# Expert layer in nineteen blocks of 128 token slots, with bf16 weight tables written to DRAM for two of the four experts

### What is the reference?

```python
x = x + attn(layernorm(x), ...)       # 8 x 2048 x 1024, 8 heads of 128, chunks of 64
def ffn(x, Wr, br, We1, be1, We2, be2):
    logits = jnp.einsum('blh,he->ble', x, Wr) + br
    top_expert = jnp.argmax(logits, axis=-1)
    mask = jax.nn.one_hot(top_expert, 4, dtype=x.dtype)
    for e in range(4):                # We1 (4, 1024, 4096), We2 (4, 4096, 1024)
        h1 = jax.nn.relu(jnp.einsum('blh,hf->blf', x, We1[e]) + be1[e])
        oe = jnp.einsum('blf,fh->blh', h1, We2[e]) + be2[e]
        out = out + mask[..., e:e + 1] * oe
x = x + ffn(layernorm(x), ...)
```

### Which lines change?

The slots come in 19 blocks of 128 instead of 11 of 256. A block runs all 4096 hidden features at once, through eight chunks of 2 MB, each replaced after its use for the next block. Products with We1 are 128 columns wide instead of 256, four to a PSUM bank, and the second product's banks alternate between blocks. During attention GpSimd issues 32 casting DMAs (three in each of the first chunks) that copy experts 1 and 2 to two bf16 tables in DRAM. Each chunk is gathered from these tables where the next block's expert is 1 or 2; from the fourth block on a second, casting gather from the fp32 table follows for expert 3. Whichever does not apply has indices out of bounds. Tokens are gathered up to five blocks ahead into eight buffers.

```diff
-NB = 11
-NSUB = 2 * NB
-PASSES = [(b, half) for lo in range(0, NB, 2) for half in range(2) for b in range(lo, min(lo + 2, NB))]
-NP = len(PASSES)
+NS = 19
...
     we1 = np.asarray(inputs["L0_ffn_We1"])
     d["we1t"] = np.ascontiguousarray(
-        we1.reshape(4, 8, 128, 8, 512).transpose(0, 3, 2, 1, 4).reshape(4096, 4096))
+        we1.reshape(4, 8, 128, 4, 1024).transpose(0, 3, 2, 1, 4).reshape(2048, 8192))
     we2 = np.asarray(inputs["L0_ffn_We2"])
     d["we2t"] = np.ascontiguousarray(
-        we2.reshape(4, 8, 4, 128, 1024).transpose(0, 1, 3, 2, 4).reshape(4096, 4096))
+        we2.reshape(4, 4, 8, 128, 1024).transpose(0, 1, 3, 2, 4).reshape(2048, 8192))
...
+    k.x2g = lambda b, lo=0, hi=1026: xg[:, b % 8 * 1026 + lo:b % 8 * 1026 + hi]
+    xht = bf(4096)
+    k.xhT = lambda b: xht[:, b % 4 * 1024:b % 4 * 1024 + 1024].rearrange("p (k t) -> p k t", k=KC)
...
+        for i in tables_in(n):
+            cast_weights(eng, k, dr, i)
         if n == 12:
             eng.wait_ge(k.sem.s_dt, 4)
-            for c in range(4):
+            for c in range(2):
                 first_expert(eng, k, dr, 1, c)
 
     eng.wait_ge(k.sem.s_u2v, NCH)
     eng.wait_ge(k.sem.s_rhs, 2 * NCH)
     eng.wait_ge(k.sem.s_l2x, 4 * NCH)
-    for c in range(3):
-        first_expert(eng, k, dr, 2, c)
+    first_expert(eng, k, dr, 2, 0)
     eng.wait_ge(k.sem.s_p, 2 * NCH)
-    for b in range(2):
-        for u in range(2):
-            g.memset(k.x2g(b, u), 0.0)
-    eng.drain()
-    last_token, last_weight, last_bias = eng.to_reg(2047), eng.to_reg(4095), eng.to_reg(511)
+    for b in range(3):
+        g.memset(k.x2g(b), 0.0)
+    eng.drain()
+    last_token, last_weight, last_bias = eng.to_reg(2047), eng.to_reg(2047), eng.to_reg(511)
+    last_cast = eng.to_reg(1023)
     for slot in range(3):
         eng.wait_ge(d_st(k, slot), 16 * ((18 - slot) // 3))
     eng.wait_ge(k.sem.s_idx, 1)
-    gather_tokens(nc, eng, k, dr, 0, last_token)
-    gather_tokens(nc, eng, k, dr, 1, last_token)
-    first_expert(eng, k, dr, 2, 3)
+    for b in range(3):
+        gather_tokens(nc, eng, k, dr, b, last_token)
+    for layer, c in ((1, 2), (2, 1), (1, 3)):
+        first_expert(eng, k, dr, layer, c)
     gather_bias(nc, k, dr, 0, last_bias)
-    for c in range(4, 8):
-        first_expert(eng, k, dr, 1, c)
-    for c in range(4, 8):
+    gather_bias(nc, k, dr, 1, last_bias)
+    for c in (2, 3):
         first_expert(eng, k, dr, 2, c)
-    for b in range(2, 4):
-        for u in range(2):
-            g.memset(k.x2g(b, u), 0.0)
-    eng.drain()
-    gather_bias(nc, k, dr, 1, last_bias)
-    gather_tokens(nc, eng, k, dr, 2, last_token)
-    gather_tokens(nc, eng, k, dr, 3, last_token)
-    for i, (b, half) in enumerate(PASSES):
-        w = 4 * half
+    for b in range(3, 8):
+        g.memset(k.x2g(b), 0.0)
+    eng.drain()
+    for b in range(3, 6):
+        gather_tokens(nc, eng, k, dr, b, last_token)
+    eng.wait_ge(k.sem.d_cast, 16 * 32)
+    for b in range(NS):
         for layer, c in STEPS:
-            if b + 1 < NB and layer == 1:
-                eng.wait_ge(k.sem.s_h1, 16 * i + 4 * c + 4)
-                next_weights(nc, k, k.w1f(w + c), dr["we1t"], b, w + c, last_weight, d_w1(k, w + c))
-            if b + 1 < NB and layer == 2:
-                eng.wait_ge(k.sem.s_g2f, 4 * i + c + 1)
-                next_weights(nc, k, k.w2f(w + c), dr["we2t"], b, w + c, last_weight, d_w2(k, w + c))
-            if (layer, c) == (1, 1) and i > 0 and PASSES[i - 1][1] == 1:
-                eng.wait_ge(k.sem.s_y, 4 * i)
-                scatter_tokens(nc, eng, k, out_d, PASSES[i - 1][0], last_token)
-        if half == 0 and 2 <= b < 10:
-            eng.wait_ge(k.sem.s_be2, b - 1)
-            gather_bias(nc, k, dr, b, last_bias)
-        if half == 0 and 2 <= b < NB - 2:
-            eng.wait_ge(d_y(k, b + 2), 32 * ((b - 2) // 4 + 1))
-            gather_tokens(nc, eng, k, dr, b + 2, last_token)
-        if half == 1 and b == 9:
-            eng.wait_ge(k.sem.s_be2, 9)
-            gather_bias(nc, k, dr, 10, last_bias)
-    eng.wait_ge(k.sem.s_y, 4 * NP)
-    scatter_tokens(nc, eng, k, out_d, NB - 1, last_token)
-    for slot in range(4):
-        eng.wait_ge(d_y(k, slot), 32 * ((NB + 3 - slot) // 4))
+            if layer == 1:
+                eng.wait_ge(k.sem.s_h1, 8 * b + 2 * c + 2)
+            else:
+                eng.wait_ge(k.sem.s_g2f, 4 * b + c + 1)
+            if b + 1 < NS:
+                from_table(nc, k, dr, b + 1, layer, c, last_cast)
+            if 1 < b < NS - 1 and (layer, c) != STEPS[0]:
+                last_expert(nc, eng, k, dr, b + 1, *STEPS[STEPS.index((layer, c)) - 1], last_weight)
+            if (layer, c) == (1, 1) and b > 0:
+                eng.wait_ge(k.sem.s_y, 2 * b)
+                scatter_tokens(nc, eng, k, out_d, b - 1, last_token)
+        if b + 2 < NS:
+            eng.wait_ge(k.sem.s_be2, b + 1)
+            gather_bias(nc, k, dr, b + 2, last_bias)
+        if b >= 1 and b + 5 < NS:
+            if b >= 3:
+                eng.wait_ge(d_y(k, b - 3), 16 * ((b - 3) // 8 + 1))
+            gather_tokens(nc, eng, k, dr, b + 5, last_token)
+        if 1 < b < NS - 1:
+            last_expert(nc, eng, k, dr, b + 1, *STEPS[-1], last_weight)
+    eng.wait_ge(k.sem.s_y, 2 * NS)
+    scatter_tokens(nc, eng, k, out_d, NS - 1, last_token)
+    for slot in range(8):
+        eng.wait_ge(d_y(k, slot), 16 * ((NS + 7 - slot) // 8))
 
 
...
-def next_weights(nc, k, to, table, b, c, last_weight, sem):
-    nc.gpsimd.indirect_dma_start(out=to, out_offset=None, in_=table[:], in_offset=rows_at(k.widx_u[:, b + 1, c:c + 1]),
-                                 bounds_check=last_weight, oob_is_err=False).then_inc(sem, 16)
+def tables_in(n):
+    return range(3 * n, min(3 * n + 3, 32))
+
+
+def cast_weights(eng, k, dr, i):
+    rows = slice(i // 2 * 64, i // 2 * 64 + 64)
+    to, src = (dr["w1b"], dr["we1t"]) if i % 2 == 0 else (dr["w2b"], dr["we2t"])
+    eng.dma_start(to[rows, :], src[rows.start + 512:rows.stop + 512, :]).then_inc(k.sem.d_cast, 16)
+
+
+def from_table(nc, k, dr, b, layer, c, last):
+    to, table, sem = (k.w1f(c), dr["w1b"], d_w1(k, c)) if layer == 1 else (k.w2f(c), dr["w2b"], d_w2(k, c))
+    nc.gpsimd.indirect_dma_start(out=to, out_offset=None, in_=table[:], in_offset=rows_at(k.widx_u[:, b, c:c + 1]),
+                                 bounds_check=last, oob_is_err=False).then_inc(sem, 16)
...
+def last_expert(nc, eng, k, dr, b, layer, c, last):
+    to, table, sem = (k.w1f(c), dr["we1t"], d_w1(k, c)) if layer == 1 else (k.w2f(c), dr["we2t"], d_w2(k, c))
+    eng.wait_ge(sem, 32 * (b - 1))
+    nc.gpsimd.indirect_dma_start(out=to, out_offset=None, in_=table[:], in_offset=rows_at(k.wid3_u[:, b, c:c + 1]),
+                                 bounds_check=last, oob_is_err=False).then_inc(sem, 16)
...
-    for u in range(2):
-        tensor_tokens(nc, eng, k, 0, u)
-    for i, (b, half) in enumerate(PASSES):
-        w = 4 * half
-        eng.wait_ge(k.sem.s_xT2, 2 * (b + 1))
+    tensor_tokens(nc, eng, k, 0)
+    for b in range(NS):
+        eng.wait_ge(k.sem.s_xT2, b + 1)
         for layer, c in STEPS:
             if layer == 1:
-                eng.wait_ge(d_w1(k, w + c), 16 * (b + 1))
-                for fi in range(4):
-                    j = 16 * i + 4 * c + fi
-                    if j >= 3:
-                        eng.wait_ge(k.sem.s_relu, j - 2)
+                eng.wait_ge(d_w1(k, c), weights_at(b))
+                for fi in range(8):
+                    j = 32 * b + 8 * c + fi
+                    if j % 4 == 0 and j >= 12:
+                        eng.wait_ge(k.sem.s_relu, j - 8)
                     for kc in range(KC):
-                        mm = nc.tensor.matmul(pk[j % 3][:, 0:256], k.w1(w + c)[:, kc, fi * 128:(fi + 1) * 128], k.xhT(b)[:, kc, :],
+                        mm = nc.tensor.matmul(hidden(k, j), k.w1(c)[:, kc, fi * 128:(fi + 1) * 128], k.xhT(b)[:, kc, :],
                                               start=(kc == 0), stop=(kc == KC - 1))
-                    mm.then_inc(k.sem.s_h1, 1)
+                    if j % 4 == 3:
+                        mm.then_inc(k.sem.s_h1, 1)
                 continue
-            if c == 0 and i > 0:
-                eng.wait_ge(k.sem.s_y, 4 * i)
-            if c == 0 and i == 0:
+            if c == 0 and b > 1:
+                eng.wait_ge(k.sem.s_y, 2 * b - 2)
+            if c == 0 and b <= 1:
                 eng.wait_ge(k.sem.s_idx, 1)
-            eng.wait_ge(d_w2(k, w + c), 16 * (b + 1))
-            eng.wait_ge(k.sem.s_relu, 16 * i + 4 * c + 4)
-            for fs in range(4):
-                for u in range(2):
-                    for jh in range(2):
-                        mm = nc.tensor.matmul(pk[4 + u * 2 + jh][:, 0:512], k.h1(c * 4 + fs)[:, u * 128:(u + 1) * 128],
-                                              k.w2(w + c)[:, fs, jh * 512:(jh + 1) * 512], start=(c == 0 and fs == 0), stop=(c == 3 and fs == 3))
```

(228 more changed lines are left out.)

30 lines of the change are left out of this document (11 added, 19 removed).

### What did one profiled run look like?

How to read it: one execution, slowest core, us unless ns; L and a number is a source line. 1 busy time by engine, 2 the same in 40 slices (tenths; PEclk the granted TensorE clock), 3 DMA queues, 4 the chain that set the end, 5 groups by cost and what they waited for, 6 DMA issues and landing times.

```text
span 1302.8 us, 22971 instructions; the slowest of 8 cores (1274.3 to 1302.8 us)
## 1 busy us (share of the span) xinstructions
PE 1021.3 (78%) x8204; PEld 701.6 (54%) x8204; DVE 464.2 (36%) x1105; ACT 462.1 (35%) x919; POOL 433.4 (33%) x354
## 2 busy tenths in 40 slices
PE   1624676789799599545299997989998989999995
PEld 1513453566466466433166654656565656667663
DVE  5577658556767765431011101110120011002110
ACT  4543453556477355221023322322232223223221
POOL 2013331444365373140423332323332333333400
PEclk9966796788799699768599999999999999999998
DMA  6650020011011019879400397969897979200100
GB/s 148 116 97 17 2 66 17 33 50 49 18 51 66 33 54 175 121 164 172 104 1 6 67 177 176 171 122 205 178 189 129 199 160 185 73 17 18 48 1 1
DMA packets 44845, 119.81 MB, mean 92 GB/s; under 512 B 22336, under 2 KB 23232, under 8 KB 36544
## 3 DMA queue, kind: packets, MB, share of 16 engines
q0 software_dynamic: 36816, 94.10, 39.0%
q1 hardware_dynamic: 7920, 24.23, 5.8%
HBM read 410.95 MB, written 19.94 MB: 331 GB/s over the span
## 4 chain that ended last, share of the span: by engine, by line
PE 53%; DMA 16%; DVE 11%; issue 10%; DVEq 4%; ACT 3%; POOL 2%; another core or an unknown queue 1%; ACTq 0%; POOLq 0%; SPq 0%
PE pq L940 18%; PE pq L927 16%; DMA arena<-we2t,widx_u 14%; PE pq L803 3%; PE pq L748 3%; PE pq L898 2%; DMA arena<-x 1%; DVE arena L1079 1%; DVE arena L1219 1%; PE pq L681 1%; PE pq L685 1%; DVEq L1220 1%; PE pq L682 1%; PE pq L692 1%; DVE arena L1223 1%
## 5 line engine op out<-in xcount | busy, mean ns | idle before, releaser
L927 PE MATMUL pq<-arena 128*128 128x256 bf16 x2816 | 325.6, 276 | 53.1 <-DMA arena<-we1t,widx_u 41.6
L1563 ACT ACTIVATE arena<-pq,arena 128x256 bf16<-128x256 f32 x352 | 163.7, 474 | 523.2 <-PE pq L927 497.3
L940 PE MATMUL pq<-arena 128*128 128x512 bf16 x1408 | 321.4, 383 | 25.7 <-DMA arena<-we2t,widx_u 24.5
L927 PEld LDWEIGHTS pq<-arena 128*128 128x128 bf16 x2816 | 276.9, 99 | 102.9 <-issue 57.0
L940 PEld LDWEIGHTS pq<-arena 128*128 128x128 bf16 x1408 | 137.8, 99 | 181.4 <-issue 35.2
L1069 DVE TENSOR_TENSOR arena<-pq,arena 128x512 f32<-128x512 f32 x88 | 54.6, 683 | 402.6 <-PE pq L940 402.6
L472 POOL DMA_INDIRECT arena<-we2t,widx_u x80 | 79.5, 994 | 199.7 <-PE pq L940 192.9
L472 POOL DMA_INDIRECT arena<-we1t,widx_u x80 | 83.2, 1040 | 179.7 <-PE pq L927 170.1
L498 POOL TENSOR_TENSOR arena<-arena 128x1024 bf16<-128x1024 bf16 x32 | 77.7, 2448 | 79.1 <-DVE arena L1234 79.1
L1444 DVE COPY arena<-pq 128x1024 bf16<-128x1024 bf16 x22 | 15.2, 692 | 225.8 <-PE pq L963 225.8
L803 PE MATMUL pq<-arena 128*128 128x512 bf16 x256 | 66.5, 408 | 0.9 <-ACT arena L1693 0.9
(11 more groups left out here) (222 smaller groups left out, 1331.3 us busy)
## 6 DMA issues: line engine op xcount, KB each, us to landing
arena<-x SPq DMA_DIRECT2D x29, 512.0 KB, 3.9
x2d<-arena SPq DMA_DIRECT2D x16, 513.0 KB, 6.3
arena<-we1t POOLq DMA_DIRECT2D x8, 1024.0 KB
arena<-we2t POOLq DMA_DIRECT2D x8, 1024.0 KB
arena<-wwT POOLq DMA_DIRECT2D x1, 2048.0 KB, 21.7
arena<-woT POOLq DMA_DIRECT2D x1, 2048.0 KB, 18.1
arena<-we1t,widx_u POOLq DMA_INDIRECT x80
arena<-we2t,widx_u POOLq DMA_INDIRECT x80
```

The costliest lines, as they stand in the source:

```text
L927: mm = nc.tensor.matmul(pk[j % 3][:, 0:256], k.w1(w + c)[:, kc, fi * 128:(fi + 1) * 128], k.xhT(b)[:, kc, :], start=(kc == 0), stop=(kc == ...
L940: mm = nc.tensor.matmul(pk[4 + u * 2 + jh][:, 0:512], k.h1(c * 4 + fs)[:, u * 128:(u + 1) * 128], k.w2(w + c)[:, fs, jh * 512:(jh + 1) * 5 ...
L1563: s.activation(k.h1(f), k.pk[j % 3][:, 0:256], AF.Relu, bias=k.be1g(b)[:, 16 * half + f:16 * half + f + 1]).then_inc(k.sem.s_relu, 1)
```

### How long did it take before?

| what | value |
|---|---|
| time, median of 3 | 1297.37 us (1296.84 to 1301.83) |
| the profiled execution's own time | 1304.35 us |
| its span on the slowest core, core 1 | 1302.8 us |
| PE busy, of that span | 1021.3 us (78%) |
| products with We1 (L927), with We2 (L940) | 325.6 us and 321.4 us busy |
| POOL busy | 433.4 us (33%) |
| shares of the chain that ended last | PE 53%, DMA 16%, DVE 11%, issue 10% |
| software DMA queue | 94.10 MB, 39.0% of 16 engines |

### Did it help?

The kernel now needs 11.3% more time.

| | before | after |
|---|---|---|
| ratio of the times | 1 | 1.1133 (95% interval 1.1093 to 1.1174) |
| median of all timed executions | 1298.3 us | 1487.78 us |
| profiled execution, slowest core | 1302.8 us (core 1) | 1444.1 us (core 5) |
| median span of cores 0 to 3 / 4 to 7 | 1294.9 / 1279.1 us | 1357.5 / 1437.7 us |

The forecast was 1264 us, faster.

A forecast was written before the change was run, and what follows sets the result against it. From the first expert pass on, TensorE was taken as the bound, with waits for weights. Blocks -67, switch stalls +26, casts and later start +8 gave -33 us: 1264 us, between 1225 and 1312.

The forecast's parts named there:

- forecast: 4 us: During attention: 32 MB of casts fall where the DMA share is 0.15; 4 us allowed for slowed loads and GpSimd issues.
- forecast 28.6 us: Expert blocks of 128: 256 x 0.056 + 64 x 0.216 + 0.45 us for transposes = 28.6 us, weight loads hidden.
- the 67 us saved: Expert blocks: from block 1 near 646 us, 18 blocks take 515 us, where 21 passes needed 582: 67 us less.
- forecast: 25 + 25 + 40 us in place of 64 us of stalls: Expert switches: each stalls by its transfer less about 1.75 blocks (50 us); 90 us in place of 64, +26.
- not 224: Gathers from bf16 tables: estimated near the casting transfers' best, 215 GB/s, with 75 us for 16.8 MB.
- the forecast's 90: Expert switches: 90 us for expert 3's casting transfer; also 90 us as the sum of the three stalls.
- 119 us against 79: Expert passes before the change: some 79 us lost of a 661 us span, about 15 of them tail.
- The way to slower that the forecast named: Switches: bf16 gathers at most 165 GB/s, three stalls of 52 us make 156, time about 1330 us; slower overall 0.23.

### Why was the forecast wrong, and where the time went?

**The main cause.** Two things that the forecast priced at 4 us or not at all cost some 75 to 80 us each on the slowest cores: the casts during attention, and the second gather per chunk.

**The casts (forecast: 4 us, measured: 78 us).** The casts are the 32 copies of two experts' weights to bf16 tables in DRAM. They were priced by idle capacity: DMA engines 15% busy, 32 MB to move. But attention does not need capacity, it needs its 0.5 MB stores and loads to land soon, since each residual tile's load waits for the store that empties its buffer. Stores landed in 6.3 us before; in the changed kernel they took a median of 28 us between 100 and 560 us and up to 54 us. The end of attention moved from 560.0 to 637.8 us. With the casts added to the kernel before and nothing else, it moved to 640.3 us and the time from 1322 to 1390 us; with the casts and the tables taken from the new kernel, it was back at 560 to 567 us. The mechanism fits the packets: those of the casts' queue were 33.56 MB / 1536 = 22 KB, those of SyncE's, which carries the stores and loads, 13.65 MB / 3744 = 3.6 KB. If the engines alternate between the two queues packet by packet, SyncE gets 3.6 of 25.5 KB, 15 of the stretch's 104 GB/s, and a store of 0.525 MB takes 35 us, by this estimate; 28 was measured. The Trainium skill, "DMA: Bandwidth & Descriptors", section "Queues, rings and completion order", says that each DMA engine takes turns among its queues a whole packet at a time; by that rule, the trace agrees in size. No run varied the packet size, so that the late landings come from this turn-taking is not shown. Spreading the casts over 16 chunks instead of 11 did not help: attention ended another 2 to 34 us later. On core 1 both orders had lost about as much per cast, 2.7 and 2.5 us, by the ninth of 16 chunks; the thinner one lost more behind it, where casts and the first expert's loads came together.

**The second gather per chunk (forecast: nothing, measured: most of the 80 us by which cores 4 to 7 fell behind cores 0 to 3).** It is the one for expert 3, empty wherever another expert is next. It was counted as GpSimd time, and GpSimd has room. But on cores 4 to 7 TensorE lost 51 to 86 us in the products with We1 to waits that no semaphore explains, in which it started a product only every 0.7 to 1.5 us, most densely while GpSimd issued mostly empty gathers back to back, 1.26 us apart, with the DMA engines nearly idle. Core 1 issued such bursts too and lost nothing. Without the second gather core 5's waits fell from 80.8 to 10.3 us and its span from 1444.1 to 1277.1 us. The median of cores 0 to 3, which had no such waits, fell by 77 us in the same step, mainly as the third switch then came from a bf16 table; that leaves some 90 of the 167 us for the starving. Blocks of 128 without casts and tables, with one gather per chunk, had at most 10 us of these waits; with a second gather added that never moves anything, on another chip, there were 54 to 85 us of them, that time on cores 0 to 3. The forecast had no term for a wait that belongs to no semaphore. What links TensorE's waits to GpSimd's gathers stays open, and also what decides which half of the chip suffers. The Trainium skill, "Runtime: NRT & Kernel Launch", section "Instruction fetch mechanics", says that instructions come by DMA in blocks of 16 KiB, read ahead and so mostly hidden. The instruction queue in the changed kernel's profile shows 84 packets of 1.38 MB together, 16 KB each, in agreement. The gaps, though, fall between single products, some twenty in a row, and not once per block, so a late block alone would not give their pattern; no run here tested it.

**The block of 128 slots (forecast 28.6 us, measured 28.55 us on cores 0 to 3).** Products of 128 columns start 56 ns apart with their weight loads hidden, and the 67 us saved by computing 19 x 128 slots instead of 11 x 256 are real.

**The switches of expert (forecast: 25 + 25 + 40 us in place of 64 us of stalls).** The forecast took a stall as the transfer of 16.8 MB less the 1.75 blocks (50 us) of work beside it. Gathers from the bf16 tables ran at 289 GB/s and more, not 224: with a single gather per chunk such a switch cost 7 us and then 1 or less, near the formula's 5. In the changed kernel the formula gives 8, 8 and 44 us with the measured rates, and the switches cost 15, 21 and 66. On the first two GpSimd waited for each table gather before it issued the next but one; in the third, at 179 GB/s (94 us for 16.8 MB, close to the forecast's 90), the mean granted clock was 0.73. Neither was tested as the cause. That the sum of 102 us came so near the forecast's 90 is partly luck: the rate was priced too low, and the stall at a given rate too low as well. It hides that the blocks in place are a loss with fp32 tables: blocks of 128 without casts or tables took 1.0395 of the time before, each switch costing 54 to 60 us on core 1 (169 us together) where two halves in rotation had kept stalls at some 64 us.

**The sum.** Core 1: attention +77.8, the start of block 1 against the indices +2.7 (84.6 us against 81.9), blocks -67, stalls and tail +40 (119 us against 79): +53.5, measured +53.1. Core 5 went from 1277.1 to 1444.1 us: +74.8 for attention and 80.8 us of starved TensorE make 156 of the 167 us; the other 11 are what is left of blocks, stalls and clock together, not told apart there. The way to slower that the forecast named, bf16 gathers at only 165 GB/s, did not come: they ran at 289 GB/s or more.
